# Row sums of the softmax exponentials taken by a VectorE reduction instead of ScalarE's accumulator, in the last seven steps of the attention

**Profiler page.** The page is one execution under the profiler, slowest core; times in us unless marked ns, Lnnn a source line. Parts: engine busy times, 40 slices in busy tenths (PEclk is TensorE's granted clock), DMA queues, the critical chain, the costliest instruction groups (busy, mean ns, idle before and its releaser), DMA issues.

```text
span 192.4 us, 4279 instructions
## 1 busy us (share of the span) xinstructions
PE 185.2 (96%) x1387; PEld 156.3 (81%) x1387; DVE 136.5 (71%) x528; ACT 131.8 (68%) x405; POOL 119.5 (62%) x134
## 2 busy tenths in 40 slices
PE   6997999999999999999999999999999999999993
PEld 6995889988899888999877868787778888888882
DVE  2878975986658656766988368879897656666680
ACT  2667988879978698877897964544546556556561
POOL 2398489579965566573666774766565466656630
PEclk9999999999999999999999999999999999999998
DMA  5988920000000000000000097424100496330001
GB/s 184 268 249 244 375 85 0 0 5 2 3 0 2 3 2 0 3 0 3 2 0 5 9 264 227 138 80 126 39 0 10 160 308 204 131 126 2 0 0 55
DMA packets 11157, 15.95 MB, mean 83 GB/s; under 512 B 1120, under 2 KB 5856, under 8 KB 11136
## 3 DMA queue, kind: packets, MB, share of 16 engines
q1 hardware_dynamic: 10848, 15.29, 25.3%
q10 hardware_dynamic: 288, 0.39, 0.7%
HBM read 15.09 MB, written 0.59 MB: 81 GB/s over the span
## 4 chain that ended last, share of the span: by engine, by line
PE 74%; DVE 11%; ACT 8%; issue 3%; POOL 2%; DVEq 0%; POOLq 0%
PE bank L910 12%; PE bank L911 11%; PE bank L912 11%; PE bank L955 7%; PE bank L984 7%; PE bank L997 6%; PE bank L965 6%; ACT probs L458 4%; PE bank L1075 3%; PE bank L1074 3%; PE bank L1077 3%; PE bank L1004 3%; DVE bank L785 2%; DVE ctx_hl L789 2%; DVE probs L643 1%
## 5 line engine op out<-in xcount | busy, mean ns | idle before, releaser
L418 POOL TENSOR_TENSOR ctx<-x_sb,gates_all 128x512 f32<-128x512 f32 x32 | 41.6, 1300 | 28.4 <-ACT x_sb L492 19.1
L343 POOL TENSOR_TENSOR probs<-probs,row_inv 128x512 f32<-128x512 f32 x32 | 33.4, 1042 | 29.8 <-DVE row_inv L652 29.8
L458 ACT ACTIVATE probs<-probs,row_min 128x128 f32<-128x128 f32 x128 | 49.6, 396 | 0.0
L643 DVE CUSTOM_DVE_ANT_0 probs<-bank,bias 128x128 f32<-128x128 f32 x128 | 29.1, 285 | 14.5 <-PE bank L955 14.4
L789 DVE TENSOR_TENSOR ctx_hl<-bank,wv_hl 128x512 fp32r<-128x512 f32 x34 | 23.5, 690 | 15.6 <-ACT wv_hl L498 15.5
L498 ACT ACTIVATE wv_hl<-bank 128x512 fp32r<-128x512 f32 x34 | 20.4, 599 | 16.3 <-DVE bank L785 15.3
L492 ACT ACTIVATE x_sb<-bank 128x512 f32<-128x512 f32 x34 | 20.3, 596 | 16.1 <-PE bank L912 15.2
L458 ACT ACTIVATION_READ_ACCUMULATOR probs<-probs,row_min 128x1 f32 x128 | 25.0, 195 | 0.0
L785 DVE TENSOR_TENSOR bank<-bank,ctx 128x512 f32<-128x512 f32 x32 | 22.2, 694 | 1.5 <-PE bank L912 0.9
L479 ACT ACTIVATE probs_t<-bank 128x512 f32<-128x512 f32 x32 | 19.0, 593 | 6.1 <-PE bank L965 5.9
L965 PE MATMUL bank<-ident,probs 128*128 128x128 f32 x128 | 19.7, 276 | 0.9 <-ACT probs_t L479 0.4
(11 more groups left out here) (133 smaller groups left out, 405.1 us busy)
## 6 DMA issues: line engine op xcount, KB each, us to landing
gates_all<-gates_scratch SPq DMA_DIRECT2D x32, 256.0 KB, 3.8
w_raw<-experts SPq DMA_DIRECT2D x1, 3264.0 KB, 12.0
w_raw<-wq SPq DMA_DIRECT2D x2, 256.0 KB, 4.5
w_raw<-wv SPq DMA_DIRECT2D x2, 256.0 KB, 7.2
wo_sb<-wo SPq DMA_DIRECT2D x1, 512.0 KB, 8.4
out_t<-normed_t SPq DMA_DIRECT2D x2, 256.0 KB, 2.9
x_sb<-x SPq DMA_DIRECT2D x2, 128.0 KB, 3.7
w_raw<-wk ACTq DMA_DIRECT2D x1, 256.0 KB, 4.1
```

What stands on the lines that cost most here:

```text
L343: nc.gpsimd.tensor_tensor(at, at, over(row_inv[:, s % 2], T), ALU.mult).then_inc(probs_ready, 1)
L418: nc.gpsimd.tensor_tensor(gated[:, k % 2, :], silu[:, k % 2, :], gates_all[:, g % RING, :], ALU.mult).then_inc(gated_done, 1)
L458: last = nc.scalar.activation(at, at, ACT.Exp, scale=-1.0, bias=row_min[:, s % 2, h:h + 1], accum_out=row_sum[:, s % 2, h:h + 1])
L643: last = nc.vector.tensor_tensor_reduce(out=probs[:, s % 4, h, :], in0=scores_ps[h % 2][:, (s % 2 * 2 + h // 2) * T:(s % 2 * 2 + h // 2 + ...
```

**Starting point.**

| what | value |
| --- | --- |
| median of the timed runs | 194.31 us |
| profiled execution, its own time | 194.21 us |
| its span | 192.4 us |
| TensorE busy | 185.2 us (96%) |
| VectorE busy | 136.5 us (71%) |
| ScalarE busy | 131.8 us (68%) |
| GpSimd busy | 119.5 us (62%) |
| VectorE busy, 95 to 105 us | 8.73 of 10 us |
| ScalarE busy, 95 to 105 us | 8.48 of 10 us |
| ScalarE's exponentials, 128x128, 128 of them | 49.6 us |
| ScalarE's reads of the accumulator, 128 of them | 25.0 us |

**Task.**

```
q, k, v = layernorm(x) @ Wq, ctx @ Wk, ctx @ Wv
dots    = q @ k.T / 8, causal mask          # per batch and head, 128 x 128
attn    = softmax(dots)                     # exp(dots - row max) / row sum
x       = x + (attn @ v) @ Wo + bo
h       = layernorm(x)
x       = x + shared(h) + sum_e g[:, e] * expert_e(h)   # g from a top-4 softmax of h @ gate_w.T
```

**Modification.** Steps 25 to 31 (`SUMS_APART` is 25) no longer have the accumulator output in their exponentials. In the same steps VectorE first reduces the 128x512 tile of exponentials along the row to four sums, waits for that, and then takes the reciprocals as before.

```diff
+    SUMS_APART = ALL_STEPS - STEPS + 1
...
                 for h in range(GH):
                     at = probs[:, s % 4, h, :]
-                    last = nc.scalar.activation(at, at, ACT.Exp, scale=-1.0, bias=row_min[:, s % 2, h:h + 1], accum_out=row_sum[:, s % 2, h:h + 1])
+                    if t < SUMS_APART:
+                        last = nc.scalar.activation(at, at, ACT.Exp, scale=-1.0, bias=row_min[:, s % 2, h:h + 1], accum_out=row_sum[:, s % 2, h:h + 1])
+                    else:
+                        last = nc.scalar.activation(at, at, ACT.Exp, scale=-1.0, bias=row_min[:, s % 2, h:h + 1])
                 last.then_inc(exps, 1)
...
             def invert_sums(t, s, first=False):
                 dve.wait_ge(exps, t + 1)
+                if t >= SUMS_APART:
+                    nc.vector.tensor_reduce(row_sum[:, s % 2], probs[:, s % 4], AX_X, ALU.add).then_inc(sums_made, 1)
+                    dve.wait_ge(sums_made, t - SUMS_APART + 1)
                 if not first:
                     dve.wait_ge(probs_ready, t - 1)
                 nc.vector.reciprocal(row_inv[:, s % 2], row_sum[:, s % 2]).then_inc(invs_done, 1)
```

More of the change, by code:

```diff
@@ L208, in xattn_moe_program @@
         scores_made, masked, exps = sem("scores_made"), sem("masked"), sem("exps")
-        invs_done, probs_ready = sem("invs_done"), sem("probs_ready")
+        sums_made, invs_done, probs_ready = sem("sums_made"), sem("invs_done"), sem("probs_ready")
         probs_t_made, probs_t_ready, mixed = sem("probs_t_made"), sem("probs_t_ready"), sem("mixed")
```

**After the run.** The edit cost 1.3% of the run time.

| what | before | after |
| --- | --- | --- |
| median of the timed runs | 194.37 us (5 runs, 194.08 to 194.71) | 196.61 us (5 runs, 196.50 to 198.26) |
| ratio to the kernel before | | 1.0126, 95% interval 1.0096 to 1.0155 |
| profiled execution, its own time and span | 194.21 us, 192.4 us | 198.26 us, 196.5 us |
| start of step 23's transpose | 89.65 us | 90.04 us |
| start of step 31's transpose | 112.66 us | 115.44 us |

The account below looks back on a forecast made before the run. TensorE's idle time before the experts counts, with VectorE binding its loop between 93 and 106 us. Five reductions, 3.4 us, less 0.6, 0.4 and 0.5 give 1.9 us more; small gaps may take 0.2: 196.0 us, range 195.0 to 197.1.

Parts of the forecast that it names:

- VectorE and not ScalarE bound the loop: Between 93 and 106 us, the loop feeding TensorE was said to wait for VectorE: step 27's sums 98.45, reciprocal 99.56.
- priced a reduction with its wait: One more VectorE instruction a step, 0.65 to 0.70 us with its wait; steps 25 to 29 add five, 3.4 us.
- 0.6 us fall into VectorE's idle time: Before step 29's transpose, VectorE's idle time (0.27 us at 102.91, 0.31 at 97.02) takes back about 0.6 us.
- 0.4 us into slack before step 29's transpose: Step 29's product lay ready before its transpose at 106.80 us; that time absorbs 0.4 us.
- 2.4 us late there: At step 29's transpose TensorE was expected about 2.4 us late, after 0.6 and 0.4 off 3.4 us.
- the gap of about 0.5 us before step 31's transpose: TensorE's wait for ScalarE's copy before the transpose at 112.66 us closes, as relieved ScalarE is ready; 0.5 us back.
- ScalarE's relief: In each changed step, ScalarE was said to be spared four accumulator reads of 0.20 us.
- steps 30 and 31 as a wash: In steps 30 and 31 the reduction was said to replace about as much time on ScalarE.
- The sum of 1.9 us: Net TensorE delay ahead of the experts: 3.4 - 0.6 - 0.4 - 0.5 = 1.9 us.
- The counter-argument: ScalarE's chain, 102.6 to 112.5 us: three times 0.7 less 1.3 us leaves 193.5 us; faster by over 0.3%, chance 0.07.

**Why the prediction was right on the direction and the mechanism, and short on the size.**

The main cause of the measured outcome: in steps 25 to 29 VectorE had hardly any idle time, and each reduction of 0.68 us came ahead of results that TensorE waits for. TensorE's waits for GpSimd's normalised product, which itself waits for VectorE's reciprocals, grew from 0.4 to 2.5 us, and a new wait of 1.05 us came up for `y`, the attention's sum of a batch that VectorE takes out of TensorE's bank. With the change in those five steps alone the stretch from step 23's transpose of the probabilities to step 31's took 25.71 us, with the whole change 25.40, and 23.01 before it.

- The prediction said that VectorE and not ScalarE bound the loop between 93 and 106 us. That held. With the accumulator kept on ScalarE and the reductions added, the kernel took 196.94 us, near the 196.61 us of the change; with neither of them (old row sums used) it took 193.91 us, only 0.46 us below the kernel before. Set beside the changed kernel and the kernel before, which differ from these two only in ScalarE's reads, no transpose ahead of step 31's lies more than 0.02 us apart.
- It priced a reduction with its wait at 0.65 to 0.70 us. It measured 0.71 us from its start to the reciprocal's, so five cost 3.55 us and not 3.4: a small miss. The Trainium skill's page "VectorE: DVE Perf Modes", section "The perf-mode tier table", has this operation only in the slowest mode; the trace agrees, with 0.68 us for 512 columns where VectorE's cast of 512 columns in SBUF took 0.42 us.
- It let 0.6 us fall into VectorE's idle time and 0.4 us into slack before step 29's transpose, and so expected TensorE 2.4 us late there. It was 2.91 us late (20.06 us after step 23's transpose instead of 17.15). This is the step that was most mis-sized, and what it lacked is a term: an addition of the router took 0.67 us instead of 0.21, since the delay had moved it beside a GpSimd subtraction. With GpSimd's splits moved away it took 0.22 us and TensorE was 2.46 us late, near the forecast.
- The Trainium skill's page "SBUF — State Buffer", section "Who interferes with whom", states that a VectorE instruction with two inputs in SBUF and a GpSimd instruction that reads SBUF block each other, and that the one that comes second waits for the whole of the other. By that rule the addition, which reads two slices of one SBUF tile, ends when the subtraction does; the trace agrees, with 0.08 us between the two ends.
- It said that the gap of about 0.5 us before step 31's transpose would close. It did: no wait stands before that transpose any more, and the delay shrank from 2.91 to 2.39 us. Its reason, that ScalarE is spared its reads, is a little over half of it: with the change in steps 25 to 29 alone, where ScalarE had its reads back for steps 30 and 31, the delay still shrank from 2.92 to 2.70 us.
- It took ScalarE's relief as four reads of 0.20 us a step. It is 0.38 us a step: four exponentials end after 1.26 us where they ended after 1.65. And it took steps 30 and 31 as a wash, where the reduction replaces as much time on ScalarE. With the change in these two alone the kernel took 193.89 us instead of 194.37 (ratio 0.9972, interval 0.9957 to 0.9987): VectorE was idle there, GpSimd's products still lay ready 0.8 to 1.5 us before their transposes, and ScalarE reached the load of its next function tables 0.6 us earlier. In the whole change most of that is hidden, since TensorE comes late anyway; 0.31 us remain.
- The sum of 1.9 us became 2.39 us in the trace and 2.24 us in the medians; 196.61 us stands inside the range of 195.0 to 197.1 that was given around 196.0. With GpSimd's splits moved away, and so without the held-up addition, the stretch was 1.94 us longer than before the change. That this comes so near the sum is in part luck: the 0.5 us of the closed gap had the right size on a reason that was only half of it and had its reads at twice their price. The counter-argument, by which the three steps of exponentials in the chain of waits would give 2.1 us back against 1.3 us of new VectorE work, had the wrong price (three times 0.38 us by the trace) and the wrong engine.

What stays open: how often a wait of 1.3 us in the experts occurs, in which TensorE waits for a VectorE instruction held up by GpSimd (the profiled execution of the changed kernel has it, and of eight profiled kernels two), and whether the 0.45 us of the held-up addition reach the end of the kernel. The medians with GpSimd's splits moved, 196.77 against 196.61 us, do not show them.

**What to carry to other kernels.**

Before work is moved from one engine to another, read who is late at each step: the source's last end, the target's next start, and the consumer's wait. Here, before the change, step 27's exponentials were done 1.1 us before its reciprocal started, in the stretch where the move cost time, and VectorE waited 0.4 and 0.7 us for them in steps 30 and 31, where it gained; a change that is good in two steps and bad in five should be made in the two. Spare time of the receiving engine in sum isn't enough: around the second pair of batches VectorE had 7.6 us of waits for scores, and the same change made in seven steps there still cost 1.2 us, as two results that TensorE needed stood behind reductions in VectorE's order.

**What the runs showed of the hardware.**

- A read of ScalarE's accumulator has a record of 0.19 to 0.20 us, but costs the engine about 0.1 us: 128x128 exponentials start 0.385 us apart with it and, worked out from four of them in 1.27 us, 0.29 us apart without.
- A VectorE instruction of 0.21 to 0.23 us with both inputs in SBUF took 0.67 us and 1.36 us when it began 0.41 us and 0.01 us after a GpSimd instruction of 1.00 us and 1.29 us that reads SBUF, and ended 0.08 us after it in both. In the kernel before the second pair started within 0.01 us of each other too, but VectorE's took 0.23 us and GpSimd's 0.10 us more than usual. Over eight profiled kernels the order fell six times this way and twice the other, and in those two TensorE waited 1.3 us. A GpSimd instruction on a single column did not hold VectorE up: in the kernel before an addition with both inputs in SBUF took its usual 0.23 us at 104.99 us, 0.31 us into a GpSimd one of 0.55 us. There the measurement differs from the rule of the Trainium skill's page "SBUF — State Buffer", section "Who interferes with whom", by which the second waits for the whole of the first.
- VectorE's reductions, with one input, took as long beside GpSimd instructions (0.68 and 0.69 us at 110.08 and 112.59 us of the changed kernel, next to GpSimd's of 109.99 and 112.05) as without them (0.68 us at 97.67); the Trainium skill's page "SBUF — State Buffer", section "Who interferes with whom", states the same of them, and this trace agrees.
